# A two-layer gated cross-attention decoder on one core: bf16 parts in the first experts, earlier loads, and a bias moved to ScalarE

### Which function is being tuned?

```python
x = x + jnp.tanh(g_xattn[0]) * _L0_xattn_ref(_layernorm(x), ctx, mask, Wq, bq, Wk, bk, Wv, bv, Wo, qn_w, kn_w)
x = x + jnp.tanh(g_ffn[0]) * _L0_ffn_ref(_layernorm(x), gate_weight, wi, wo)
x = x + jnp.tanh(g_xattn[1]) * _L1_xattn_ref(_layernorm(x), ctx, Wq, bq, Wkv, bkv, Wp, bp)
x = x + jnp.tanh(g_ffn[1]) * _L1_ffn_ref(_layernorm(x), Wr, Wg, Wu, Wd, Wsg, Wsu, Wsd)
```

```python
mask = one_hot(argmax(gate))                 # 800 x 8
ranks = cumsum(mask, axis=0) - mask          # place of a token in its expert
mask = mask * (ranks < C)
combine = (mask * probs)[:, :, None] * one_hot(sum(mask * ranks))[:, None, :]
dispatch_data = einsum('tec,th->ech', combine != 0, tokens)
h = gelu(dispatch_data @ wi);  ans = einsum('tec,ech->th', combine, h @ wo)
```

### What was edited?

It has these parts, all in one kernel:

1. Wq and bq are loaded by ln0's SP stream, after the gates (`ahead`), with semaphores of their own; `big` belongs to the whole program. `set_up` 2 is waited for by ACT only before the first queries are stored, and by PE before the constant. DVE's `weights_ready` runs after the first queries are taken out.
2. The constant is computed after the scores of slot 0 and copied after that slot's subtraction.
3. `weigh` does its first 4 matmuls ahead of `spread_sum`, and 8 behind it.
4. moe0: ranks, dispatch and transposes use bf16. The masks are exact in bf16; the rows are split into three bf16 parts whose sum is multiplied in f32 accumulation. ACT and POOL make the parts during the routing. `disp` is written in 14 pieces, by halves of the experts, and PE takes each as it comes. Two experts are transposed before the pairs, and two more within each pair.
5. kvq1: `bias` is the second load and is split before the queries are taken out; bp is loaded fourth, and POOL's work on it waits for the split.
6. The first head's keys and queries are loaded by kvq1's SP stream before the stores of the values, after POOL has cleared `qb` twice; these buffers lie in an area that the context used. The wait for the values' stores moves to `head(0)` and to the first outputs. Some of attention1's buffers lie in `vint`.
7. `bias(t)` leaves DVE; ACT computes it from `top` ahead of its exponentials.

```diff
@@ layer_norm, SP @@
+            if ahead is not None:
+                ahead(sync)
@@ attention0 @@
-            sync.dma_start(wq, Wq.rearrange("(c p) n -> p c n", p=P)).then_inc(wq_in, 16)
-            sync.dma_start(bq_all, bq.to_broadcast([P, NH * HD])).then_inc(bias_in, 16)
...
             pe.wait_ge(wq_in, 16)
-            pe.wait_ge(set_up, 2)
...
-            pe.wait_ge(wo_in, 16)
-            for h in range(NH):
-                mm = pe.matmul(OB[0:S, 0:D], bvw[:, h // G, :], wo[:, h, :], start=(h == 0), stop=(h == NH - 1))
-            mm.then_inc(cst_ready, 1)
+            def constant():
+                pe.wait_ge(wo_in, 16)
+                pe.wait_ge(set_up, 2)
+                for h in range(NH):
+                    mm = pe.matmul(OB[0:S, 0:D], bvw[:, h // G, :], wo[:, h, :], start=(h == 0), stop=(h == NH - 1))
+                mm.then_inc(cst_ready, 1)
+
             for s in range(NSLOT):
                 scores(s)
+                if s == 0:
+                    constant()
                 if s:
+                    weigh(s - 1, range(THIRD))
                     spread_sum(s - 1)
-                    weigh(s - 1, range(KC))
+                    weigh(s - 1, range(THIRD, KC))
                 turn_max(s)
@@ moe0 @@
+            pool.wait_ge(pool_own, 2)
+            pool.tensor_copy(before16[:, :], before[:, :]).then_inc(set_up, 1)
+            pool.tensor_copy(ones16[:, :], ones[:, :]).then_inc(set_up, 1)
+            pool.tensor_copy(ident16[:, :], ident[:, :]).then_inc(set_up, 1)
+            pool.wait_ge(part_done, 1)
+            pool.tensor_tensor(xrest[:, 0], xrow[:, :, :], xpart[:, 0], ALU.subtract).then_inc(rest_done, 1)
+            pool.wait_ge(part_done, 2)
+            pool.wait_ge(rest_done, 1)
+            pool.tensor_tensor(xrest[:, 1], xrest[:, 0], xpart[:, 1], ALU.subtract).then_inc(rest_done, 1)
...
-            dve.nop().then_inc(masked, 1)
+            dve.tensor_copy(mask16[:, :, :], mask).then_inc(masked, 1)
...
+            for at in EXPERTS_OF:
+                for n in range(NT):
+                    dve.tensor_tensor(disp[:, n, at, :], slot_is[:, n, :].unsqueeze(1).to_broadcast([P, 4, CAP]),
+                                      kept[:, n, at].unsqueeze(2).to_broadcast([P, 4, CAP]),
+                                      ALU.mult).then_inc(spread, 1)
...
+            act.copy(xpart[:, 0], xrow[:, :, :]).then_inc(part_done, 1)
+            act.wait_ge(rest_done, 1)
+            act.copy(xpart[:, 1], xrest[:, 0]).then_inc(part_done, 1)
             act.wait_ge(to_exp, 1)
             act.activation(gate[:, 2], gate[:, 2], ACT.Exp).then_inc(exp_done, 1)
+            act.wait_ge(rest_done, 2)
+            act.copy(xpart[:, 2], xrest[:, 1]).then_inc(part_done, 1)
...
-            pe.wait_ge(spread, NT)
+            pe.wait_ge(part_done, 3)
             for j in range(4):
-                k, half = j // 2, j % 2
+                half, k = j // 2, j % 2
                 for n in range(NT):
                     rows = P if n < NT - 1 else TR
+                    if k == 0:
+                        pe.wait_ge(spread, NT * half + n + 1)
+                    for i in range(3):
+                        mm = pe.matmul(bank[2 + j][:, 0:W4], xpart[0:rows, i, n, k * P:(k + 1) * P],
+                                       disp[0:rows, n, EXPERTS_OF[half], :].rearrange("p e c -> p (e c)"),
+                                       start=(n == 0 and i == 0), stop=(n == NT - 1 and i == 2))
@@ kvq1 @@
+            sync.dma_start(bias[:, :], bkv.to_broadcast([P, 2 * C])).then_inc(b_in, 16)
             sync.dma_start(qbias[:, :], bq.to_broadcast([P, C])).then_inc(wq_in, 16)
-            sync.dma_start(bias[:, :], bkv.to_broadcast([P, 2 * C])).then_inc(w_in, 16)
+            sync.dma_start(bpb[:, :], bp.to_broadcast([P, D])).then_inc(bp_in, 16)
...
+            sync.wait_ge(q_stored, 16 * 12)
+            for i in range(NS):
+                sync.wait_ge(stored_k[i], 16 * NU // NS)
+            sync.wait_ge(heads_cleared, 1)
+            for g in range(NR):
+                sync.dma_start(kb[32 * g:32 * g + 32, 0, :], k_dram[0, g, 0:32, :]).then_inc(kv_in0, 16)
+            for g in range(NR):
+                sync.dma_start(qb[32 * g:32 * g + 32, 0, g, :], q_dram[0]).then_inc(kv_in0, 16)
             for j in range(NPIECE):
                 sync.wait_ge(v_done, j + 1)
...
-            for i in range(2):
-                sync.wait_ge(stored_v[i], 16 * NPIECE // 2)
...
+            pool.wait_ge(b_split, 1)
             pool.tensor_scalar(bpb[:, :], bpb[:, :], gate_col, None, ALU.mult).then_inc(bp_own, 1)
...
+            pool.wait_ge(v_ready, NU)
+            pool.memset(qb[:, 0], 0.0)
+            pool.memset(qb[:, 1], 0.0).then_inc(heads_cleared, 1)
@@ attention1 @@
+                act.wait_ge(max_found, t + 1)
+                act.activation(nb[:, t % 2:t % 2 + 1], top[:, t % 2:t % 2 + 1], ACT.Identity, bias=ln255[:, :],
+                               scale=-1.0).then_inc(bias_done, 1)
                 act.wait_ge(bias_done, t + 1)
...
-                dve.tensor_scalar(nb[:, t % 2:t % 2 + 1], top[:, t % 2:t % 2 + 1], -1.0, LN255,
-                                  ALU.mult, ALU.add).then_inc(bias_done, 1)
```

More of the change, by code:

```diff
@@ L105, in _, with layer_norm @@
             pool.memset(ones[:, :], 1.0).then_inc(made, 1)
-def layer_norm(nc, stage, ident, xres, xnT, xrow=None, x_src=None, g_src=None, gates=None, add_src=None, gate=None):
+def layer_norm(nc, stage, ident, xres, xnT, xrow=None, x_src=None, g_src=None, gates=None, add_src=None, gate=None,
+               ahead=None):
     HALVES = ((0, 4), (4, NT))
@@ L872, in _ @@
             for j in range(4):
-                k, half = j // 2, j % 2
+                half, k = j // 2, j % 2
                 for n in range(NT):
                     rows = P if n < NT - 1 else TR
-                    mm = pe.matmul(bank[2 + j][:, 0:W4], xrow[0:rows, n, k * P:(k + 1) * P],
-                                   disp[0:rows, n, 4 * half:4 * half + 4, :].rearrange("p e c -> p (e c)"),
-                                   start=(n == 0), stop=(n == NT - 1))
-                mm.then_inc(xd_ready, 1)
@@ L1173, in kvq1 @@
         stored_k = [sp.sem(f"stored_k{i}") for i in range(NS)]
-        stored_v = [sp.sem(f"stored_v{i}") for i in range(2)]
+        stored_v = v_kept
         block = ctx.enter_context(nc.Block())
@@ L1357, in _ @@
             own(dve.memset(vabs[:, 0, :], 0.0))
-            dve.wait_ge(q_cleared, 1)
-            dve.wait_ge(wq_in, 32)
-            for n in range(NT):
-                dve.wait_ge(q_ready, n + 1)
-                dve.tensor_tensor(q[0:q_rows(n), n, :], q_out[n][0:q_rows(n), :], qbias[0:q_rows(n), :],
-                                  ALU.add).then_inc(q_evac, 1)
-            dve.wait_ge(w_in, 32)
+            dve.wait_ge(b_in, 16)
             own(dve.tensor_copy(bsplit[0:1, :], bias[0:1, :]))
@@ L1373, in _ @@
             dve.nop().then_inc(b_split, 1)
+            dve.wait_ge(q_cleared, 1)
+            dve.wait_ge(wq_in, 32)
+            for n in range(NT):
+                dve.wait_ge(q_ready, n + 1)
+                dve.tensor_tensor(q[0:q_rows(n), n, :], q_out[n][0:q_rows(n), :], qbias[0:q_rows(n), :],
+                                  ALU.add).then_inc(q_evac, 1)
             qh = q.rearrange("p n (h d) -> p n h d", h=H1)
@@ L1604, in outputs @@
                 kind, h, first, count = groups[j]
+                if j == 0:
+                    for i in range(2):
+                        dve.wait_ge(v_kept[i], 16 * VPIECES // 2)
                 dve.wait_ge(pv_done, NR * (first + count))
@@ L1630, in evacuate @@
                         largest(t - 1)
-                    if u == 1 and t:
-                        bias(t - 1)
                     if j is not None and u == 2:
@@ L1642, in _ @@
             largest(NTILE - 1)
-            bias(NTILE - 1)
             dve.wait_ge(exp_done, NR * NTILE)
@@ L1786, in build_program @@
         layer_norm(nc, "ln2", ident, xres, xnT)
-        with nc.sbuf_tensor("all_sq", [P, NTILE], F32) as sq, nc.sbuf_tensor("all_svc", [P, DC], F32) as svc:
+        with nc.sbuf_tensor("all_sq", [P, NTILE], F32) as sq, nc.sbuf_tensor("all_svc", [P, DC], F32) as svc, \
+                nc.sbuf_tensor("all_area", [P, AREA], F32) as area, \
+                nc.sbuf_tensor("all_vint", [P, 2, H1, VPC, HD1], BF16) as vint:
+            kv_in0, v_kept = sp.sem("kv_in0"), [sp.sem(f"v_kept{i}") for i in range(2)]
             kvq1(nc, ident, ones, xres, gates[:, 2:3], a["bp1"], xnT, a["Wq1"], a["bq1"], a["ctxT"], a["Wkv1"], a["bkv1"],
-                 sq, svc, q_dram, k_dram, v_dram)
-            attention1(nc, ident, q_dram, k_dram, v_dram, sq, svc, a["Wp1"], xres, gates[:, 2:3])
+                 sq, svc, area, vint, kv_in0, v_kept, q_dram, k_dram, v_dram)
+            attention1(nc, ident, q_dram, k_dram, v_dram, sq, svc, area, vint, kv_in0, v_kept, a["Wp1"], xres, gates[:, 2:3])
```

191 lines of the change are left out of this document (110 added, 81 removed).

### Where does the old version spend its time?

One profiled execution on the slowest core, in us unless ns is written; L12 is line 12 of the kernel. 1 busy time (PEld: TensorE's weight loads), 2 busy tenths in 40 slices (PEclk: granted clock), 3 DMA queues, 4 the chain that ended last, 5 costly groups with the idle time before them and its releaser, 6 DMA issues. The chain is left out here.

```text
span 3234.4 us, 49602 instructions
## 1 busy us (share of the span) xinstructions
PE 2628.0 (81%) x19521; PEld 1675.1 (52%) x19521; DVE 2404.3 (74%) x3292; ACT 1676.2 (52%) x1718; POOL 1496.6 (46%) x652
## 2 busy tenths in 40 slices
PE   6899999999999996697983767666776677667689
PEld 3566666666666563485761444444444444444456
DVE  5466666667565754317997999999999999999742
ACT  3333433343343332012335888878888888888720
POOL 0022322232222322002322888888888888888810
PEclk9899999999999998698996998999899989998889
DMA  3000000000000000235865987888788878887620
GB/s 132 1 19 2 19 2 19 2 19 20 2 19 2 1 2 12 104 105 138 201 152 131 165 167 143 154 155 156 140 149 158 158 138 154 157 161 135 118 69 11
DMA packets 783144, 290.30 MB, mean 90 GB/s; under 512 B 714688, under 2 KB 764480, under 8 KB 782528
## 3 DMA queue, kind: packets, MB, share of 16 engines
q1 hardware_dynamic: 782912, 287.14, 43.4%
HBM read 95.69 MB, written 20.58 MB: 36 GB/s over the span
## 5 line engine op out<-in xcount | busy, mean ns | idle before, releaser
L1625 DVE CUSTOM_DVE_ANT_0 a_sc<-a_banks,all_sq 128x1536 f32<-128x1536 f32 (+1 forms) x800 | 1284.8, 1654 | 30.6 <-PE a_banks L1674 27.0
L1562 POOL TENSOR_SCALAR a_pt<-a_pp 128x3072 bf16<-128x3072 uint8 x400 | 1091.0, 2751 | 248.2 <-DMA a_pp<-a_pi 236.3
L1575 ACT ACTIVATE a_pi<-a_sc,a_nb 128x2888 uint8<-128x2888 f32 x400 | 1076.0, 2691 | 248.7 <-DVE a_nb L1593 240.3
L1674 PE MATMUL a_banks<-a_kb,a_qb 128*128 128x512 f16 (+1 forms) x2304 | 632.3, 385 | 391.1 <-DVE a_mx L1625 343.6
L311 POOL TENSOR_TENSOR a_big<-a_big 128x2400 f32<-128x2400 f32 x32 | 168.5, 5266 | 915.4 <-ACT a_big L671 915.4
L1711 PEld LDWEIGHTS a_banks<-a_vb,a_pt 128*128 128x128 bf16 (+1 forms) x9216 | 367.0, 97 | 234.0 <-POOL a_pt L1562 64.7
L1674 PEld LDWEIGHTS a_banks<-a_kb,a_qb 128*128 128x128 f16 x2304 | 166.7, 99 | 570.5 <-DVE a_mx L1625 415.6
L1711 PE MATMUL a_banks<-a_vb,a_pt 128*128 128x16 bf16 (+1 forms) x9216 | 382.2, 171 | 42.9 <-POOL a_pt L1562 42.7
L396 PE MATMUL a_banks<-a_QT,a_KT 128*128 128x400 f32 (+1 forms) x768 | 281.6, 518 | 1.9
L410 PE MATMUL a_banks<-a_big,a_V 128*128 128x400 f32 (+1 forms) x768 | 271.0, 506 | 0.0
L533 DVE SCALAR_TENSOR_TENSOR a_big<-a_banks,a_krs,a_mt 128x400 f32<-128x400 f32 (+1 forms) x384 | 241.2, 633 | 38.2 <-PE a_banks L396 26.4
(11 more groups left out here) (243 smaller groups left out, 3044.7 us busy)
## 6 DMA issues: line engine op xcount, KB each, us to landing
a_cx<-in_ctxT SPq DMA_DIRECT2D x8, 1444.0 KB, 5.9
a_kb<-k_split SPq DMA_DIRECT2D x64, 180.5 KB, 3.7
a_kl<-k_split SPq DMA_DIRECT2D x16, 722.0 KB, 6.6
k_split<-kv_kT SPq DMA_DIRECT2D x44, 256.0 KB, 3.6
kv_ctx<-in_ctxT SPq DMA_DIRECT2D x20, 512.0 KB, 4.4
m_wi<-in_wi SPq DMA_DIRECT2D x8, 1024.0 KB, 8.4
m_wo<-in_wo SPq DMA_DIRECT2D x8, 1024.0 KB, 10.8
a_pp<-a_pi SPq DMA_TRANSPOSE x400, 3.7
```

What stands on the lines that cost most here:

```text
L1562: pool.tensor_scalar(pt[:, g], pp[:, g].bitcast(U8).rearrange("p b (q s) -> p b s q", s=2), 1.0, 0.0, ALU.mult, ALU.add).then_inc(conv_don ...
L1575: act.activation(pi[:, g, 0:RK], sc[:, (NR * t + g) % NPAIR, :], ACT.Exp, bias=nb[:, t % 2:t % 2 + 1], scale=1.0, accum_out=sums[:, j % 3, ...
L1625: dve.tensor_tensor_reduce(sc[:, (NR * t + g) % NPAIR, UAT[s]:UAT[s] + w], flat[:, s * 3 * BANK:s * 3 * BANK + w], sq[:, column[t]:column[ ...
L1674: mm = pe.matmul(psum[:, b, 0:w], qb[:, par, g, qt * P:(qt + 1) * P], kb[:, par, at:at + w], start=True, stop=True)
```

### How long did it take before?

| | |
|---|---|
| median of 3 runs | 3238.64 us (3234.57 to 3244.03) |
| the profiled execution | 3236.07 us |
| its span, first to last instruction | 3234.4 us |
| PE, PEld busy | 2628.0, 1675.1 us |
| DVE, ACT, POOL busy | 2404.3, 1676.2, 1496.6 us |
| mean granted TensorE clock | 0.932 |

### Faster or slower?

The kernel now needs 2.7% less time.

The changed kernel takes 3149.93 us (median of 4 runs, 3148.62 to 3150.99) where the kernel before takes 3237.37 (4 runs, 3234.57 to 3244.03): ratio 0.9727, 95% interval 0.971 to 0.9744. The prediction was 3152, range 3129 to 3174. The sum came out; several of its terms did not, and that their errors cancelled is luck.

The account below looks back on a forecast made before the run. PE was taken to bound attention0, DVE attention1, with short stages between where waits show in full. Terms summed to -85.6 from the profiled 3236.07, giving 3150.5; about half the gap to the median added gave 3152 us, range 3129 to 3174.

Parts of the forecast that it names:

- kvq1's start: First key matmul of kvq1: PE's 9.16 us idle goes once the bias is loaded second and split early; -9.2 us.
- Early query weights: Start of attention0: Wq issued during ln0 lets PE's first projection start at about 19.1; -12.4 us.
- the constant: Slot 0 of attention0: 7.15 us of PE work moved behind the scores, 6.07 of it hidden; -5.5 us.
- The hole: Slot 0 of attention0: PE's 6.07 us wait before DVE's maxima, forecast to be gone once the constant fills it.
- Four value matmuls ahead of the sums: attention0's slots: 2.8 us of matmuls cover PE's waits for POOL's sums, all of which should go; -14.5 us.
- the rival of moved waits: Slots wait for maxima instead, both subtractions stop moe0's routing, head's load slows value stores: 3168 us, chance 0.17.
- moe0: bf16 ranks, dispatch and transposes plus piecewise start, less one held DVE instruction (+3.8): pairs start earlier, -28.5 us.
- kvq1's end: Keys and queries already in place for attention1's first scores: -12.1 us, against clearing +2.3 and head's load +0.5.
- The bias off DVE: attention1, unit 1: the bias instruction costs DVE 0.06 us a tile, 100 tiles; -6.2 us.
- more comes back: Rival: slots regain the loads' 27.4 us and no DVE instruction is held in moe0; 3135 us, chance 0.14.
- The rival on the other side: attention1: ACT's step needs exponential table reloads, 5.5 us a tile, so the kernel gets slower, 3462 us; chance 0.02.
- the threshold: attention1: ACT becomes the bound from 2.4 us a tile of added work, and the gain is gone from 3.3.

Follow-up runs that it names:

- both pairs: Changed kernel with the sums' matmul again before all 12 value matmuls: 3150.59 us, ratio 0.973; kernel before with only the 4-ahead split: 3233.43 us, ratio 0.9984.

### Why was the prediction right, and where it was not?

The time was right because -85.6 was forecast and -86.6 came between the marks (-86.2 in the profiled executions), but of the terms five were off by +5.7 (slots), +3.5 and -1.5 (kvq1), -1.8 (its end) and -5.4 (attention1), and the others by less than 1 each. Errors of both signs came to about -1 in sum, and that is luck: two of them, in kvq1's start and in attention1, were things that the sum did not know of.

- **Early query weights, the constant.** Right in place and size. The hole came back when undone, and it cost more than the term, 5.9 us and a slower clock behind it. The early weights were not undone in any run; they rest on the timeline.
- **Four value matmuls ahead of the sums.** The mechanism was right: no wait is left, PE's idle fell by 16.0 us, and no wait for the maxima took its place (the rival of moved waits). The size was wrong: 8.8 us in the profile, 0.7 to 4.5 in the medians, for 14.5. The step that failed is the one at the end of the sum, "PE's clock is the largest thing that I do not price": I gave it as noise of either sign, and here it has one. In both pairs idle time of PE that was removed was paid back in part at the lower level.
- **moe0.** -28.9 for -28.5. The held DVE instruction was there, once, at 2.0 us for 3.8: this hold lasted from when DVE came to when POOL's instruction ended, and not that instruction's 3.57. By the Trainium skill's rule ("SBUF — State Buffer", "Who interferes with whom") each subtraction can stop DVE; the trace agrees (2.23 us for 0.22), and only one met a DVE instruction. The 1.8 us less went for the most part into the transposes, 5.3 for 4.0.
- **kvq1's start.** -5.7 for -9.2. The step that failed: "Now the bias is the second load" was taken as costless. I did not count what it was moved past: the query bias became the third load, and PE's wait covers it. The experiment with a semaphore of its own gives -9.5. The -1.5 behind it was in no term and stays open.
- **kvq1's end.** The scores follow 1.5 us behind the last rounding (forecast 1.7); the clearing held one DVE instruction (2.0 for 2.3); the head's load did not slow the stores, whose 8 roundings took 0.9 us less than before.
- **The bias off DVE.** 6.1 us as an instruction, to the tenth. The step that failed is that it is only an instruction: taken from behind unit 1 it also lets the exponentials start 1.2 us earlier, and two of five stalls vanish, the better part of another 5.5 us. No term and no rival had that; "more comes back" named other causes.
- **The rival on the other side** priced ACT's step by its spare of 2.4 us a tile. No table load stands in attention1 behind the first tile's, and the step takes 0.29 us; by the Trainium skill ("ScalarE: Activation LUTs", the section on table sets) identity is in every set: the trace agrees, with 100 such steps of 0.29 us and no load between them. But the threshold was wrong. At the old place, behind unit 1, 0.1 us was spare and not 2.4, and the late bias on ACT cost 30 us. What saved the change is that its ACT step also moved ahead of unit 1.

### What carries over to other kernels?

An engine's idle time in a stage is not its slack at a given instruction: read what waits for the end of that instruction (here a buffer taken 0.23 us later) before giving it more work. When a load is moved ahead of others, list each load that it passes and each wait that counts them together. And where TensorE is the bound, take the time of a removed wait as an upper bound until the clock is read: compare its busy time and granted clock over the same instructions before calling the difference won.
